# Slots that carry their expert, a turn 0 with an order of its own, and rotations in pairs

### Which function is being tuned?

```python
q, k = apply_rope(xn @ Wq), apply_rope(xn @ Wk)       # 16 heads of 16, one key/value head, rotary on 8 of 16
scores = where(0 <= i - j < 64, q k^T / 4, masked)    # window of 64
attn = softmax(scores) @ (xn @ Wv) @ Wo + bo
logits = xn @ router_w
topk_idx = top_k(logits + router_bias, 4)             # of 64 experts
gates = softmax(logits)[topk_idx]; gates /= gates.sum()
routed = sum over the 4: gates * (silu(xn @ wg[e]) * (xn @ wu[e])) @ wd[e]
shared = two experts of hidden width 256 on every token
out = x + attn + routed + shared
```

### Which lines change?

The routing packs the expert number into the low bits of each lifted slot: counts are multiplied by `CODE`, the starts get `ramp` (0 to 63) added, and slot and expert are split again by rounding. That takes the place of the index search over `lifted`. The slot step is cut in two: both adds of starts, then both maximum searches. Both rank results go through one bank. Turn 0 leaves the loop and gets an order of its own, on TensorE, ScalarE and VectorE; tiles 2 and 3 are projected in the normalization stage, tiles 4 to 8 in turn 0, tiles 9 to 15 one a turn in turns 1 to 7. Routing runs mostly one step a turn. GpSimd rotates tile pairs (0 and 1 stay single), in turns 2, 4, 6 and 8 for the later ones, and scatters five times a turn from turn 1, each tied to a point of the turn. The first three down-weight groups still load in turns 7 to 9; the next ones start in turn 13, and what is left of them follows after the loop.

```diff
@@ -46,7 +46,9 @@
 EPS = 1e-5
-LIFT = 2.0 ** 14
+CODE = 64.0
+LIFT = 2.0 ** 20
+ROUND = 1.5 * 2.0 ** 23
 BEYOND, TAKEN = 3.0e38, -3.0e38
@@ -57,7 +59,7 @@
     part = np.arange(P)
-    rows = lambda a: np.ascontiguousarray(a.reshape(TPB, P, ROT).transpose(1, 0, 2).reshape(P, TPB * ROT))
+    rows = lambda a: np.ascontiguousarray(np.repeat(a.reshape(TPB, P, 1, ROT), 2, 2).transpose(1, 0, 2, 3).reshape(P, TPB * 2 * ROT))
     f32 = {
@@ -67,8 +69,8 @@
         "identb": np.eye(P),
-        "before": (part[:, None] < part[None, :]),
-        "ones": np.ones((P, P)),
+        "before": CODE * (part[:, None] < part[None, :]),
+        "ones": CODE * np.ones((P, P)),
         "ramp": np.tile(np.arange(P), (P, 1)),
@@ -214,7 +216,7 @@
     qtok = [r[:, :, 0:SROWS].rearrange("p h (c d) -> p h c d", d=HD) for r in qrow]
-    rope = [ar.take(H * 2 * ROT).rearrange("p (h i d) -> p h i d", h=H, i=2) for _ in range(2)]
+    rope = [ar.take(2 * H * 2 * ROT).rearrange("p (t h n) -> p t h n", t=2, h=H) for _ in range(2)]
     rest = ar.take(H * HD).rearrange("p (h d) -> p h d", d=HD)
@@ -321,10 +323,12 @@
-    ROUTE = ((1, 1, 1), (1, 0, 1))
-    route_at = lambda T: ROUTE[T] if T < len(ROUTE) else (0, 0, 2 - T % 2 if T < 12 else 1)
+    ROUTE = {8: (1, 1), 13: (0, 2)}
+    route_at = lambda T: ROUTE.get(T, (1, 0) if T < 8 else (0, 1))
     EXPERT_ROW, EXPONENTS, BIAS_AT = 13, 4, 18
-    SCATTERED_AT = lambda T: 6 if T in (NT - 4, NT - 3) else 4
+    SCATTERED = 5
+    ROTATED_AT = {2: 8, 4: 10, 6: 12, 8: 14}
+    roped_with = lambda T: T + 1 if T < 2 else 2 + T // 2
@@ -332,10 +336,10 @@
-    AHEAD = (2,)
-    LATE_TILES = (((3,), (), (4, 5), (6,)), ((7,), (), (), (8,))) + tuple(((), (), (), (t,)) for t in range(9, NT))
-    late_tile = lambda T, i: LATE_TILES[T][i] if T < len(LATE_TILES) else ()
-    proj_bank = lambda T: bank[5 if T in (4, 6) else 7]
+    FIRST_LATE = 9
+    late_tile = lambda T: (FIRST_LATE + T - 1,) if T + FIRST_LATE <= NT else ()
+    proj_bank = lambda T: bank[{4: 2, 5: 3, 7: 2, 8: 3}.get(T, 7)]
+    rank_bank = bank[5]
@@ -412,8 +416,8 @@
                 wide_reader.append((s["proj_q"], T + 1))
-            elif T == 6:
-                pe.wait_ge(s["proj_q"], 5)
+            elif T > 6:
+                pe.wait_ge(s["proj_q"], T - 2)
             for c in range(NC):
@@ -478,8 +482,8 @@
                 pe.wait_ge(s[f"placed{T % 2}"], (T // 2 + 1) * MROWS * 16)
-            if n == 0:
-                pe.wait_ge(s["rank_read"], 2)
+            if n < 2:
+                pe.wait_ge(s["proj_q"], 8 + n)
             if n >= 2:
@@ -523,7 +527,7 @@
                 else:
-                    pe.wait_ge(s["proj_q"], 2 * TPB - 1)
+                    pe.wait_ge(s["rank_read"], 2)
                     pe.wait_ge(s["kv_out"], B)
@@ -569,12 +573,12 @@
-            pe.wait_ge(s["biased"], 1)
-            pe.wait_ge(s["logit"], 1)
-            pe.wait_ge(s["kv_out"], 2)
+            kvr_read()
+            if i:
+                pe.wait_ge(s["rank_read"], 1)
             pe.wait_ge(s["member"], i + 1)
             here = member[:, 8 * i:8 * i + 8, :]
-            ranks = bank[2 + i][:, :].rearrange("p (t e) -> p t e", e=E)
+            ranks = rank_bank[:, :].rearrange("p (t e) -> p t e", e=E)
             pe.matmul(ranks, k16["before"], here, start=True, stop=False, skip_group_check=True)
@@ -698,7 +702,7 @@
                 keys_and_logits(T - 1)
-            if T in (2, 4):
+            if T in (2, 4, 6, 8):
                 project(T // 2 - 1)
@@ -707,48 +711,49 @@
         keys_and_logits(NT - 1)
-        for t in AHEAD:
-            project(t)
         stack_k(1)
-        for T in range(NT):
+        maxima(0, 0)
+        stack(1, 0)
+        maxima(0, 1)
+        project(4)
+        project(5)
+        place(0)
+        stack(1, 1)
+        project(6)
+        project(7)
+        totals()
+        rank(0)
+        project(8)
+        rank(1)
+        stack_k(2)
+        for T in range(1, NT):
             maxima(T, 0)
-            for t in late_tile(T, 0):
-                project(t)
             if T + 1 < NT:
                 stack(T + 1, 0)
-            for t in late_tile(T, 1):
-                project(t)
             if T > 1:
...
             maxima(T, 1)
-            for t in late_tile(T, 2):
-                project(t)
-            if T == 0:
-                totals()
-                for i in range(2):
-                    rank(i)
-            if T:
-                scores(T - 1, 0, 0)
-                scores(T - 1, 0, 1)
+            scores(T - 1, 0, 0)
+            scores(T - 1, 0, 1)
             if T + 1 < NT:
...
                 attention(T - 2)
-            if T:
-                scores(T - 1, 1, 0)
-                scores(T - 1, 1, 1)
-            for t in late_tile(T, 3):
+            scores(T - 1, 1, 0)
+            scores(T - 1, 1, 1)
+            for t in late_tile(T):
                 project(t)
+            if T == EXPERT_ROW:
+                expert_row()
             place(T)
-            if 0 < T < NT - 1:
+            if T < NT - 1:
                 weigh(T - 1, 0)
...
                 stack_k(T + 2)
-            if 0 < T < NT - 1:
+            if T < NT - 1:
                 weigh(T - 1, 1)
-            if T == EXPERT_ROW:
-                expert_row()
             if 1 < T < NT - 1:
@@ -959,37 +964,38 @@
         copy_logits(0)
-        copy_q(AHEAD[0])
         copy_logits(1)
-        for T in range(NT):
-            for t in late_tile(T, 0):
-                copy_q(t)
-            if T + 2 < NT:
+        cast(2, 0)
+        stack(1, 0)
+        cast(2, 1)
+        copy_q(4)
+        copy_q(5)
+        stack(1, 1)
+        cast(3, 0)
+        copy_q(6)
+        copy_q(7)
+        act.wait_ge(s["c32"], 16)
+        act.activation(unread[:, :], ident[:, 0:1], ACT.Exp)
+        copy_q(8)
+        for T in range(1, NT):
+            if 1 < T < NT - 2:
                 cast(T + 2, 0)
...
                 stack(T + 1, 0)
-            for t in late_tile(T, 1):
-                copy_q(t)
             if T + 2 < NT:
                 cast(T + 2, 1)
-            for t in late_tile(T, 2):
-                copy_q(t)
-            if T:
-                scores(T - 1, 0, 0)
-                scores(T - 1, 0, 1)
+            scores(T - 1, 0, 0)
+            scores(T - 1, 0, 1)
             if T > 1:
                 attention(T - 2)
-            if T:
-                scores(T - 1, 1, 0)
-                scores(T - 1, 1, 1)
-            for t in late_tile(T, 3):
+            scores(T - 1, 1, 0)
+            scores(T - 1, 1, 1)
+            for t in late_tile(T):
                 copy_q(t)
...
                 stack(T + 1, 1)
-            if T == 0:
-                act.wait_ge(s["c32"], 16)
-                act.activation(unread[:, :], ident[:, 0:1], ACT.Exp)
             if T == EXPONENTS:
@@ -1199,7 +1205,8 @@
             dve.wait_ge(s["totals"], 1)
-            dve.tensor_copy(starts, small_bank[:, 0:2 * E].rearrange("p (i e) -> p i e", i=2)).then_inc(s["totals_read"], 1)
+            dve.tensor_scalar(starts, small_bank[:, 0:2 * E].rearrange("p (i e) -> p i e", i=2), 1.0 / CODE, None,
+                              ALU.mult).then_inc(s["totals_read"], 1)
             dve.wait_ge(s["totals_read"], 1)
@@ -1207,18 +1214,25 @@
             chain(dve.tensor_copy(starts[:, 0, :], total))
+            chain(dve.scalar_tensor_tensor(starts, starts, CODE, k16["ramp"][:, 0:E].unsqueeze(1).to_broadcast([P, 2, E]),
+                                           ALU.mult, ALU.add))
             yield
...
                 dve.wait_ge(s["ranked"], i + 1)
-                dve.tensor_tensor(lifted[:, ts, :], bank[2 + i][:, :].rearrange("p (t e) -> p t e", e=E),
+                dve.tensor_tensor(lifted[:, ts, :], rank_bank[:, :].rearrange("p (t e) -> p t e", e=E),
                                   starts[:, i, :].unsqueeze(1).to_broadcast([P, 8, E]), ALU.add).then_inc(s["rank_read"], 1)
+                yield
+            for i in range(2):
+                ts = slice(8 * i, 8 * i + 8)
                 dve.wait_ge(s["rank_read"], i + 1)
...
                 chain(ins)
-                dve.tensor_scalar(slot_i[:, ts, :], pos8[:, ts, 0:TOPK], -LIFT, None, ALU.add).then_inc(s["slots"], 1)
+                chain(dve.tensor_scalar(gate_of[:, ts, :], pos8[:, ts, 0:TOPK], -LIFT - (CODE - 1.0) / 2.0, 1.0 / CODE, ALU.add,
+                                        ALU.mult))
+                dve.tensor_scalar(slot_i[:, ts, :], gate_of[:, ts, :], ROUND, -ROUND, ALU.add, ALU.add).then_inc(s["slots"], 1)
                 yield
@@ -1228,21 +1242,14 @@
             yield
-            for i in range(4):
-                for t in range(4 * i, 4 * i + 4):
-                    ins = dve.max_index(arg8[:, t, :], pos8[:, t, :], lifted[:, t, :])
-                chain(ins)
-                yield
-                if i == 1:
-                    dve.wait_ge(s["logit"], 2)
-                    chain(dve.tensor_reduce(emax, logit, AX.X, ALU.max))
```

(114 more changed lines are left out.)

### What did one profiled run look like?

The page is one execution under the profiler, slowest core; times in us unless marked ns, Lnnn a source line. Parts: engine busy times, 40 slices in busy tenths (PEclk is TensorE's granted clock), DMA queues, the critical chain, the costliest instruction groups (busy, mean ns, idle before and its releaser), DMA issues.

```text
span 362.7 us, 8649 instructions
## 1 busy us (share of the span) xinstructions
PE 336.0 (93%) x2711; PEld 249.2 (69%) x2711; DVE 251.0 (69%) x721; ACT 181.2 (50%) x343; POOL 251.0 (69%) x506
## 2 busy tenths in 40 slices
PE   6978779898999999899999999999999999999982
PEld 3776546565765666489999999999975456655572
DVE  3878698989999997555556554444476376668686
ACT  1686478796788786454555555555542101110100
POOL 6467388887778877325656667778784777777774
PEclk9999899999999999999999999999999999999998
DMA  7760235544595576689988764587974344444444
GB/s 247 203 183 1 75 118 155 185 147 151 162 247 166 169 227 182 187 250 279 343 283 254 245 203 146 190 260 251 330 262 149 99 120 130 131 127 120 130 130 130
DMA packets 73036, 66.81 MB, mean 184 GB/s; under 512 B 9053, under 2 KB 68701, under 8 KB 72993
## 3 DMA queue, kind: packets, MB, share of 16 engines
q1 hardware_dynamic: 66433, 49.30, 45.0%
q0 software_dynamic: 6144, 16.79, 14.9%
q10 hardware_dynamic: 416, 0.18, 0.2%
HBM read 36.78 MB, written 29.23 MB: 182 GB/s over the span
## 4 chain that ended last, share of the span: by engine, by line
PE 68%; DVE 17%; ACT 6%; issue 5%; DMA 3%; SPq 1%; DVEq 0%; ACTq 0%
PE bank L665 17%; PE bank L604 15%; PE bank L690 10%; PE bank L624 7%; PE bank L639 5%; PE bank L418 3%; DVE xall L1102 3%; PE bank L555 2%; DMA wall<-in_x 2%; PE bank L530 2%; PE bank L487 2%; DVE xall L1339 2%; ACT xall L869 1%; ACT xall L861 1%; DVE xall L1096 1%
## 5 line engine op out<-in xcount | busy, mean ns | idle before, releaser
L1517 POOL DMA_INDIRECT xs_d<-spare,slot_i x64 | 63.8, 997 | 24.9 <-issue 7.3
L1609 POOL DMA_INDIRECT wall<-y_d,y_row x64 | 62.6, 978 | 25.1 <-issue 18.9
L665 PE MATMUL bank<-xall,spare 128*128 x508 | 63.9, 279 | 0.0
L1293 DVE TENSOR_TENSOR spare<-bank,spare 64x512 f32<-64x512 f32 (+1 forms) x64 | 44.1, 689 | 28.2 <-ACT spare L910 27.3
L665 PEld LDWEIGHTS bank<-xall,spare 128*128 128x128 f32 x508 | 59.4, 192 | 2.0
L1544 POOL COPY spare<-wall 128x256 f32 x127 | 48.5, 404 | 17.7 <-PE bank L665 9.0
L604 PE MATMUL bank<-xnT,xall 128*128 128x512 f32 x128 | 57.3, 594 | 0.0
L923 ACT ACTIVATE spare<-bank 128x512 f32<-128x512 f32 (+1 forms) x62 | 33.7, 593 | 26.9 <-PE bank L690 19.6
L861 ACT ACTIVATE xall<-bank 98x1024 bf16<-98x1024 bf16 x32 | 32.9, 1027 | 19.3 <-PE bank L437 19.3
L604 PEld LDWEIGHTS bank<-xnT,xall 128*128 128x128 f32 x128 | 24.1, 190 | 25.1 <-issue 24.3
L886 ACT ACTIVATE xall<-bank 128x512 f32<-128x512 f32 x16 | 9.5, 597 | 59.6 <-PE bank L604 59.6
(11 more groups left out here) (174 smaller groups left out, 631.9 us busy)
## 6 DMA issues: line engine op xcount, KB each, us to landing
y_d<-spare SPq DMA_DIRECT2D x31, 512.0 KB, 4.0
wall<-in_wg SPq DMA_DIRECT2D x16, 256.0 KB, 3.7
wall<-in_wu SPq DMA_DIRECT2D x16, 256.0 KB, 4.5
wdn<-in_wd SPq DMA_DIRECT2D x16, 256.0 KB, 4.7
spare<-xs_d SPq DMA_DIRECT2D x32, 128.0 KB, 3.1
small<-xs_d SPq DMA_DIRECT2D x32, 128.0 KB, 3.2
wall<-in_x SPq DMA_DIRECT2D x4, 512.0 KB, 6.2
base_d<-spare SPq DMA_DIRECT2D x16, 128.0 KB
```

Of the source, the lines that this page charges most:

```text
L665: ins = pe.matmul(up_bank_of(G)[:, j * P:(j + 1) * P], wcur[i % NW][:, c * 2 * F:(c + 1) * 2 * F], x_half[c][:, bass.ds(o, P)], start=c == ...
L1293: ins = dve.tensor_tensor(hT[G % 2][half, 0:n], up_bank_of(G)[F:P, 0:n], sg[0:F, 0:n], ALU.mult)
L1517: pool.indirect_dma_start(out=xs_d, out_offset=bass.IndirectOffsetOnAxis(ap=slot_i[:, T, k:k + 1], axis=0), in_=x_n[b][:, t, :], in_offset ...
L1609: pool.indirect_dma_start(out=yk[:, T, k, :], out_offset=None, in_=of, in_offset=bass.IndirectOffsetOnAxis(ap=y_row[:, T, k:k + 1], axis=0 ...
```

### What were the times without the change?

| | before |
|---|---|
| time, median of 3 runs | 364.14 us (364.0 to 364.55) |
| profiled execution, its own time | 364.02 us |
| its span in the profile | 362.7 us |
| TensorE (PE) matmuls busy | 336.0 us, 93% |
| VectorE (DVE) busy | 251.0 us, 69% |
| ScalarE (ACT) busy | 181.2 us, 50% |
| GpSimd (POOL) busy | 251.0 us, 69% |
| share of the chain that ended last | PE 68%, DVE 17%, ACT 6%, issue 5%, DMA 3% |

### What did the forecast say?

The prediction took VectorE and TensorE to bound each other in the sixteen attention turns, with a pure TensorE expert stage behind. Its terms, 1.2 + 1.5 = 2.7 us off 364.14, gave 361.4 us, range 358.9 to 364.4.

### Faster or slower?

Slower: a run takes 1.0% more time than it did.

The changed kernel takes 368.51 us (median of 12 runs, 365.37 to 370.22) against 364.07 us (12 runs, 363.6 to 366.44): a ratio of 1.0104, 95% interval 1.0072 to 1.0136. It is slower by about 1%. Its runs scatter more than those of before: five at a mean granted clock of 0.992 to 0.994 took 365.37 to 367.33 us, seven at 0.976 to 0.984 took 368.5 to 370.22 us. The profiled execution took 368.19 us.

A forecast was written before the change was run, and what follows sets the result against it.

The forecast's parts named there:

- One step a turn ... 0.75 us back in each of two such turns, 1.5 us.: VectorE's chain of waits in the attention turns: one routing step a turn and shorter slots give 1.5 us back.
- GpSimd ... its results are needed late: 0.: GpSimd with five scatters a turn and paired rotations: it lags, but its results are needed late, so 0 us.
- VectorE would be relieved by two thirds of 3.2 us: VectorE in routing: 16 index searches (3.2 us) go, and the arithmetic replacing them costs an estimated third of that.
- Turns 0 and 1, 1.2 us faster.: Around turns 0 and 1: key copy ahead of routing ends a 1.87 us wait; about 1.2 us gained of 4.3 idle.
- The strongest way to slower: Shared rank bank: second half waits for VectorE's read, TensorE starts turn 1 some 3 us later; about 366 us; slower 0.15.
- Time won in the turns reaches the end nearly whole.: Expert stage behind the attention turns is pure TensorE, so time won in the turns should reach the end nearly whole.

### Why was the prediction wrong?

It said 361.4 us, faster; the kernel took 368.51 us, slower by a ratio of 1.0104.

**The main cause is that routing steps stand ahead of a copy that TensorE waits for, and GpSimd's rotations of two tiles at once lengthen that wait.** The change put VectorE's routing steps of turns 1 to 8 ahead of its copy of the score maxima. TensorE needs that copy for its key transpose, and its weighting and output projection stand behind in program order. It waited there 7.7 us in 8 turns, 0.4 us in one before. With only the steps put back behind the copy, the rest of the change kept, the kernel took 361.18 us (ratio 0.9884); with only the steps moved ahead in the kernel before, up to two in a turn, 374.71 us (1.0267). The one removes the whole loss and more, the other makes a larger one by itself. In the changed kernel it takes both: with the steps ahead and the later tiles rotated singly it took 362.92 us (0.9956). From turn 1 to turn 15 the steps ahead cost 7.37 us with pair rotations and 2.84 us without.

**"One step a turn ... 0.75 us back in each of two such turns, 1.5 us."** This step of the prediction, that routing spread evenly and with shorter slots shortens the turns, failed. It counted how many steps a turn holds and took no account of what stands behind each. Before, a step delayed only the near-key copy, VectorE's copy of the keys that TensorE wants for the score maxima at the head of the next turn; after, it delays that and the copy of the maxima. Turns 1 to 7 lost 2.95 us and turn 8 lost 2.52. With the steps behind the copy the turns gain more than was hoped. The kernel before has five turns with two steps, not two, and TensorE's matmuls waited 6.1 us for near-key copies; with mostly one step a turn, all behind the copy of the maxima, they waited 1.4 us. Turns 1 to 14 then take 96.38 us against 99.21, and the kernel is 1.2% faster than before. What of this belongs to the slots, what to the spread and what to the rest of the change was not run.

**"GpSimd ... its results are needed late: 0."** This term was wrong too. Results needed late say nothing of what the operations do while they run. Beside two-tile operations of 0.73 us small ones of VectorE took up to 0.72 us instead of 0.17, right ahead of the copy on which TensorE waits. With the later tiles rotated singly the changed kernel took 362.92 us (0.9956); with the later tiles in pairs, and the wider buffers and tables for it, the kernel before took 367.18 us (1.0065). The two causes meet in one wait, so in the turns their cures don't add up: from turn 1 to turn 15 the changed kernel took 103.75 us, with the steps behind 96.38, with single rotations 97.42 and with both 94.58.

**VectorE would be relieved by two thirds of 3.2 us.** The searches are gone, but VectorE's busy time rose from 251.0 to 251.8 us. In the kernel with single rotations it was 247.9 us, in the one with the steps behind 249.2 us: the relief is there, and the difference fits the stretched operations.

**Turns 0 and 1, 1.2 us faster.** This term came out with the wrong sign. From start to start, turn 0 grew by 3.35 us, of which an earlier start pays 1.87; turn 1 comes 1.48 us later than before. The strongest way to slower named this place, with about 366 us, and TensorE did wait 1.89 us at the shared rank bank. But moving the second rank product into turn 1 gave 367.09 us, 1.4 us less with overlapping intervals and 0.7 to 1.2 us in the trace, and the kernel at 361.18 us has turn 1 just as late (49.96 us). So this way to slower was real, but about a third of the loss at most; its 366 us came near the measured time for another reason. Part of turn 0's length lies in VectorE: the chain that makes the starts took 2.96 us (40.46 to 43.42) next to pair rotations; with one small operation less, and GpSimd idle from 37.1 us on, it was 1.7 us before (36.52 to 38.22).

**The clock was no term of the sum for the later turns.** In the profiled execution the long idle stretch of turn 8, TensorE 0.82 us busy in 2.5, was followed by 6.5 us at half clock. Neither the kernel with the steps behind nor the one with single rotations shows it. Nor does the kernel with the second rank product in turn 1, steps and pairs as in the changed one: there turn 8 lasted 8.07 us instead of 10.20. So by that trace about 2.1 us of the profiled loss are the half clock. It fits the changed kernel's scatter, 365.37 to 367.33 us at a mean clock of 0.992 and more and 368.5 to 370.22 at 0.984 and less, though the clocks of the other runs were not traced in time. It isn't the whole loss: even the fastest execution on record, 364.82 us, is above the old median of 364.07 us.

**Time won in the turns reaches the end nearly whole.** For the changed kernel this held: 4.9 us late at the first expert matmul, 4.2 us late at the end. It failed with the steps behind and the tiles rotated singly: turn 15 began 1.6 us sooner than with the steps behind alone, yet the kernel took 364.23 us (0.9999). Its chain of waits runs through the last scatters and block loads, and TensorE's matmuls waited 1.7 us for such loads; what made the scatters late is in part open.

### What carries over to other kernels?

When filler work is woven into a loop of engines that run in order, count what stands behind each slot, not how many pieces fall into a turn: of two places, take the one whose next product is wanted latest. Off the critical path is no price of zero for GpSimd: look for VectorE operations of the same shape with two durations, and at what GpSimd does beside the long ones. And when a loop gets shorter, see which background stream, here the scatters, must be done by its end.

### What did the runs show of the hardware?

- VectorE operations of 128x16 took 0.17 us alone and up to 0.77 us around GpSimd operations of 0.73 us on 128x256; a SBUF operation of 128x256 took 0.98 instead of 0.42 us. The reductions from PSUM kept their mean (479 and 476 ns).
- TensorE worked 0.82 of 2.5 us, and then 6.5 us at 1.2 GHz, busy almost throughout. A late copy can so cost more than its own wait: turn 8 lost 2.52 us. In the kernel with the second rank product in turn 1, TensorE worked 1.30 us in the same 2.5 us, and the clock stayed at its full level.
- Loads of 128 KB blocks took 2.9 us in the median in the changed kernel. In the kernel with the steps behind the copy and the tiles rotated singly, where they started late, two on the chain took 5.87 and 6.76 us; the DMA share beside the first was 1.09.
